# Windowed cross-attention with FFN: some multiplies of v in the last step and the k transfers of the first step change engines

**Trace summary.** One profiled execution on the slowest core, in us unless ns is written; L12 is line 12 of the kernel. 1 busy time (PEld: TensorE's weight loads), 2 busy tenths in 40 slices (PEclk: granted clock), 3 DMA queues, 4 the chain that ended last, 5 costly groups with the idle time before them and its releaser, 6 DMA issues.

```text
span 306.5 us, 9641 instructions
## 1 busy us (share of the span) xinstructions
PE 276.6 (90%) x3869; PEld 186.8 (61%) x3869; DVE 272.6 (89%) x489; ACT 221.3 (72%) x428; POOL 192.1 (63%) x158
## 2 busy tenths in 40 slices
PE   6838896799999999999999999999999999689874
PEld 2324454666686668665776577666866676576731
DVE  5598997899989988999899998999898889999774
ACT  4721469578896997699787988698969876556751
POOL 8800696569466894779567956887668944454120
PEclk9975699999999999999999999999999999999999
DMA  4776516733663176605761376337621654000312
GB/s 131 185 142 44 154 15 93 161 80 26 151 96 80 15 131 124 152 0 53 200 110 58 28 182 90 120 23 140 114 73 12 84 101 88 2 2 0 105 72 103
DMA packets 148549, 27.12 MB, mean 88 GB/s; under 512 B 135569, under 2 KB 139797, under 8 KB 148505
## 3 DMA queue, kind: packets, MB, share of 16 engines
q1 hardware_dynamic: 147640, 25.98, 43.9%
q10 hardware_dynamic: 864, 0.53, 0.8%
HBM read 13.91 MB, written 4.19 MB: 59 GB/s over the span
## 4 chain that ended last, share of the span: by engine, by line
PE 60%; DVE 20%; issue 5%; ACT 5%; POOL 4%; SPq 3%; DMA 2%; POOLq 0%; ACTq 0%; DVEq 0%
PE ps_o L1212 11%; PE ps_s L1167 10%; PE ps_m L1231 7%; PE ps_t L1192 6%; PE ps_m L1244 6%; DVE v_diag L856 4%; PE ps_m L1142 4%; PE ps_m L1133 4%; PE ps_m L1125 4%; PE ps_s L1177 3%; PE ps_s L1159 3%; DVE pt L877 2%; ACT att L682 2%; SPq L398 2%; DVE row_max L862 2%
## 5 line engine op out<-in xcount | busy, mean ns | idle before, releaser
L507 POOL TENSOR_TENSOR probs<-probs,inv_sum 128x1024 f32<-128x1024 f32 x32 | 61.2, 1912 | 30.4 <-DVE inv_sum L873 30.4
L1212 PEld LDWEIGHTS ps_o<-pt,v_diag 128*128 128x128 f16 x1488 | 49.7, 98 | 32.2 <-issue 20.7
L856 DVE TENSOR_SCALAR v_diag<-v_parts,batch_of_row 128x2048 f16<-128x2048 f16 x57 | 62.9, 1129 | 0.0
L1167 PEld LDWEIGHTS ps_s<-k_diag,q_diag 128*128 128x128 f16 x1536 | 56.1, 100 | 9.9 <-issue 2.2
L1212 PE MATMUL ps_o<-pt,v_diag 128*128 128x64 f16 x1488 | 53.6, 193 | 8.0 <-DVE pt L877 4.1
L1167 PE MATMUL ps_s<-k_diag,q_diag 128*128 128x64 f16 x1536 | 57.7, 196 | 0.0
L663 ACT ACTIVATE probs<-ps_s 128x512 f32<-128x512 f32 x64 | 38.2, 596 | 23.2 <-PE ps_s L1177 23.0
L682 ACT ACTIVATE att<-ps_o 32x256 f32<-32x256 f32 x124 | 46.1, 371 | 11.7 <-PE ps_o L1212 10.6
L862 DVE TENSOR_REDUCE row_max<-ps_s 128x16 bf16<-128x512 f32 x64 | 43.1, 673 | 6.9 <-PE ps_s L1167 6.9
L501 POOL TENSOR_TENSOR half_sum<-probs 128x512 f32<-128x512 f32 x32 | 42.7, 1334 | 4.1 <-ACT probs L663 4.0
L877 DVE TENSOR_TENSOR pt<-ps_t,pt 128x512 f16<-128x512 f32 x62 | 41.3, 666 | 0.0
(11 more groups left out here) (134 smaller groups left out, 445.1 us busy)
## 6 DMA issues: line engine op xcount, KB each, us to landing
x_sb<-in_x SPq DMA_DIRECT2D x8, 512.0 KB, 4.0
c_sb<-in_ctx SPq DMA_DIRECT2D x8, 512.0 KB, 4.0
xr_sb<-in_x SPq DMA_DIRECT2D x8, 512.0 KB, 3.9
q_diag<-q_parts SPq DMA_DIRECT2D x120, 32.0 KB, 2.5
k_diag<-k_parts SPq DMA_DIRECT2D x28, 128.0 KB, 2.4
result<-x SPq DMA_DIRECT2D x14, 256.0 KB, 2.5
x<-in_L_ffn_qweight SPq DMA_DIRECT2D x4, 256.0 KB, 4.5
k_diag<-k_parts ACTq DMA_DIRECT2D x4, 128.0 KB, 3.7
```

The costliest lines, as they stand in the source:

```text
L507: pool.tensor_tensor(src, src, inv_sum[:, o % 2, :].unsqueeze(2).broadcast_to([P, CELLS, KB]), ALU.mult).then_inc(normed, 1)
L856: op = dve.tensor_scalar(v_diag[:, :, blocks, :, b, :], src, batch_of_row[:, b:b + 1], None, ALU.mult)
L1167: last = pe.matmul(bank[:, cell:cell + 2 * KB].rearrange("p (b w) -> p b w", b=2), q_diag[:, k // 2, (pr * 2 + qp) * NU // 4 + blk % (NU / ...
L1212: last = pe.matmul(value_banks(at, q // 2)[:, q % 2, cell:cell + 64], v_diag[:, vp, 4 * q + j, half * HH:(half + 1) * HH, :, :] .rearrange ...
```

**Starting point.**

| what | value |
|---|---|
| time, median of 3 | 308.57 us |
| the profiled execution: its own time / its span | 308.39 us / 306.5 us |
| busy in the span: PE, DVE, ACT, POOL | 276.6, 272.6, 221.3, 192.1 us |
| busy from 257 to 278 us (21.0 us, last step): PE, DVE, ACT, POOL | 16.89, 20.64, 11.34, 9.87 us |
| busy from 38 to 55 us (17.0 us, end of the first step): PE, DVE, ACT, POOL | 13.04, 13.56, 13.91, 13.47 us |

**Computes.**

```python
# x, ctx: (32, 64, 512); 8 heads of 8 channels, a window of 16 keys around each position
def attention(x, cond, Wq, bq, Wk, bk, Wv, bv, Wo, bo):
    q, k, v = Wq @ x + bq, Wk @ cond + bk, Wv @ cond + bv
    k, v = pad(k, 8 left, 7 right), pad(v, 8 left, 7 right)
    idx = arange(T)[:, None] + arange(16)[None, :]
    dots = einsum('bhdt,bhdtw->bhtw', q, k[:, :, idx]) * hd ** -0.5
    out = einsum('bhtw,bhdtw->bhdt', softmax(dots), v[:, :, idx])
    return Wo @ out + bo
W = (4-bit weights - zeros) * scales                       # 512 x 512
x = x + attention(layernorm(x), ctx, ...)
x = x + (layernorm(x) @ W + bias)
```

**Patch.** In the last step ACT does three of the eight multiplies into `v_diag`: batches 0 and 1 of part 0 (slots 3 and 4) and batch 0 of part 1 (in `ending`). VectorE keeps the other five, and in slots 3 and 4 it takes the remainder of the probabilities ahead of its multiply. In the first step ACT's queue issues the transfers of `k_diag` for the second step, one pair at the end of slot 5 and one at the end of slot 6, where SyncE's queue issued both behind those of `q_diag`.

```diff
--- before.py
+++ after.py
@@ -244,6 +244,7 @@
         v_rest = sem("v_rest")
         v_diag_ready = sem("v_diag_ready")
         v_diag_first = sem("v_diag_first")
+        v_diag_last = [sem(f"v_diag_last{part}") for part in range(2)]
         scored = sem("scored")
         maxed = sem("maxed")
         shifted = sem("shifted")
@@ -406,8 +407,9 @@
                         load_x(at.shift(2))
                     if nxt and s == 5:
                         spread_q(at.shift(1), 0)
-                        spread_k(sp, at.shift(1), 0)
-                        spread_k(sp, at.shift(1), 1)
+                        if at.k:
+                            spread_k(sp, at.shift(1), 0)
+                            spread_k(sp, at.shift(1), 1)
                     if nxt and more and s == 6:
                         load_c(at.shift(2))
                     if cur and s == 7:
@@ -645,15 +647,15 @@
                 act.activation(v_pairs[:, 0, LEFT:LEFT + T, half], ps_m[half][:, :], ACT.Identity,
                                bias=bv_sb[:, half:half + 1]).then_inc(v_out, 1)
 
-            def first_diagonal(at):
+            def diagonal(at, part, b, signal):
 
                 act.wait_ge(vt_ready, at.after(2, 1))
-                act.wait_ge(valued, at.before(8))
-                blocks = slice(NU // 2, NU)
+                act.wait_ge(valued, at.before(8) - (0 if part else 4))
+                blocks = slice(part * NU // 2, (part + 1) * NU // 2)
                 src = v_parts[at.par][:, :, :].rearrange("p a (u h c) -> p a u h c", h=H, c=HD)[:, :, blocks]
                 for a in range(2):
-                    op = act.activation(v_diag[:, a, blocks, :, 0, :], src[:, a], ACT.Copy, scale=batch_of_row[:, 0:1])
-                op.then_inc(v_diag_first, 1)
+                    op = act.activation(v_diag[:, a, blocks, :, b, :], src[:, a], ACT.Copy, scale=batch_of_row[:, b:b + 1])
+                op.then_inc(signal, 1)
 
             def exp_bank(at, k):
                 act.wait_ge(shifted, at.after(8, k))
@@ -716,7 +718,7 @@
                     if nxt and s in (5, 6):
                         v_half_out(at.shift(1), s - 5)
                     if nxt and s == 6:
-                        first_diagonal(at)
+                        diagonal(at, 1, 0, v_diag_first)
                     if cur and s == 7:
                         take_out(at, 0)
                     if cur:
@@ -726,6 +728,10 @@
                             take_out(st, o)
                     for st, q in lagged(s, TURN_LAG, cur, done, at):
                         main_of_probs(st, q)
+                    if is_last(at) and s in (3, 4):
+                        diagonal(at, 0, s - 3, v_diag_last[0])
+                    if at.k == 0 and s in (5, 6):
+                        spread_k(act, at.shift(1), s - 5)
                     if done and s == 7:
                         norm_x1(at.shift(-1), 0)
                         norm_x1(at.shift(-1), 1)
@@ -736,6 +742,7 @@
                 main_of_probs(last, 1)
                 exp_bank(last, 6)
                 main_of_probs(last, 2)
+                diagonal(last, 1, 0, v_diag_last[1])
                 exp_bank(last, 7)
                 take_out(last, 0)
                 main_of_probs(last, 3)
@@ -846,7 +853,7 @@
 
             def v_diagonals(at, part, batches):
 
-                if batches[0] == 0 or part == 1 and batches[0] == 1:
+                if batches[0] == (1 if part else 2 if is_last(at) else 0):
                     dve.wait_ge(vt_ready, at.after(2, 1))
 
                     dve.wait_ge(valued, at.before(8) - (4 if part == 0 and at.k else 0))
@@ -961,13 +968,16 @@
                     if done and s == 2:
                         turn_v(at, 0)
                         turn_v(at, 1)
-                    if cur and s in (3, 4):
+                    if cur and s in (3, 4) and nxt:
                         v_diagonals(at, 0, range(2 * s - 6, 2 * s - 4))
+                    if is_last(at) and s in (3, 4):
+                        rest_of_probs(at.shift(-1), s + SLOTS - REST_LAG)
+                        v_diagonals(at, 0, range(s - 1, s))
                     for st, o in lagged_octet(s, SUM_LAG, cur, done, at):
                         invert(st, o)
                     if nxt and s == 6:
                         rest_of_v(at.shift(1), 1)
-                    for st, q in lagged(s, REST_LAG, cur, done and s > 1, at):
+                    for st, q in lagged(s, REST_LAG, cur, done and (s == 2 or s > 2 and nxt), at):
                         rest_of_probs(st, q)
                     if cur and s == 7:
                         v_diagonals(at, 1, range(1, 2))
@@ -997,7 +1007,7 @@
             def ending(last, prev):
                 maxima(last, 5)
                 rest_of_probs(last, 0)
-                v_diagonals(last, 1, range(0, 2))
+                v_diagonals(last, 1, range(1, 2))
                 maxima(last, 6)
                 rest_of_probs(last, 1)
                 invert(last, 2)
@@ -1197,7 +1207,9 @@
             def values(at, q):
                 if q in (0, NQ // 2):
                     pe.wait_ge(v_diag_ready, at.after(2, q // (NQ // 2)))
-                if q == NQ // 2 and not is_last(at):
+                if is_last(at) and q in (0, NQ // 2):
+                    pe.wait_ge(v_diag_last[q // (NQ // 2)], 1 if q else 2)
+                elif q == NQ // 2:
                     pe.wait_ge(v_diag_first, at.after(1))
                 pe.wait_ge(p_rest, at.after(8, q))
                 if (at.k > 0 or q >= 2) and not (is_last(at) and q >= 6):
```

**Forecast.** VectorE was taken to bound the last step, with ACT becoming the limit after the change; in the first step PE waits 2.08 us for k_diag. 308.6 - 1.0 (last step) - 0.3 (first step) = 307.3 us, within 305.2 to 309.3.

**Outcome.** New time over old: 1.0095, so slower.

The changed kernel takes 311.5 us (median of 18 runs, 309.21 to 313.71) against 308.38 us (18 runs, 307.99 to 309.31): ratio 1.0095, 95% interval 1.0078 to 1.0112. It is slower by about 3 us, or 1 per cent. Its runs spread over 4.5 us, where those of before spread over 1.3, and the longer ones tend to have the lower mean granted clock (313.71 us at 0.948, 309.21 us at 0.970, but also 310.36 us at 0.953). The profiled execution took 312.98 us, with a span of 311.2 us at a clock of 0.954 (before: 306.5 us at 0.972), so its stretches add up to more than the median's loss.

A forecast was written before the change was run, and what follows sets the result against it.

The forecast's parts named there:

- ACT's queue runs ahead of its engine: First step: a pair's two issues hold ACT's queue about 1.5 us, but partly hide behind work already queued.
- The second pair then lands a few tenths of a us before it did: First step: the second k_diag pair lands slightly earlier, now beside the loads of c and x; 0.3 us gained.
- The strongest way to the other side: Issues stop ACT, pair leaves 1.3 us late, scores start 2 us later, end gains 0.6 us: 310.0 us; slower 0.17.
- In the last step VectorE gives up work off which only 1.0 us is gained: Last step: VectorE sheds at most 3.6 us of multiplies, but ACT becomes the limit, so 1.0 us gained.
- the first hold: Last step: ACT's first multiply starts about 264.2 us and holds the next exponential to about 266.3 us, no earlier than before.
- ACT's price of 6.5 us: Last step: ACT pays two ACTIVATEs of 1.14 us for each of three multiplies, about 6.5 us in all.
- The gain of 1.0 us: Last step: the gain counted after following ACT's and VectorE's queues, 1.0 us instead of 3.6 us.
- VectorE's next remainder of the probabilities: Last step: VectorE's remainders were to come only 0.6 to 1.0 us earlier.

**Why the prediction was wrong.**

The kernel was forecast at 307.3 us, 1.3 us faster, within 305.2 to 309.3 us, and took 311.5 us, 3.1 us slower than before. **The main cause is the second pair of k_diag: ACT's queue issues it earlier, but beside the loads of c and x and the second half of q_diag, and it lands about 2 us later (TensorE starts the second step's scores at 56.03 instead of 53.97 us). TensorE idles 4.13 us for it and is granted the 1.2 GHz level for the next slots, which adds 1.7 us in the profiled execution.** VectorE's row maxima of the scores are then 3.8 us later than before, and still are 200 us on. With only the k_diag transfers moved, and the last step as before, the kernel took 311.87 us against 308.38; with the loads held back until the pair had landed, 308.73 us; with TensorE kept busy by extra products in the wait, 310.54 us. The profiled execution of the whole change took 312.98 us, so its parts add up to more than the median's loss; in that of the moved transfers alone (311.89 us) the low clock added 0.9 us after a wait of the same length.

Point by point:

- *ACT's queue runs ahead of its engine, so the issues partly hide.* Right: the second pair was issued from 49.24 us, while the copy that precedes it in program order started at 50.16 us, and ACT's work was held by about 0.15 us. The Trainium skill's page "Advanced Engine Details and Errata", section "Sequencer Loop", says that the sequencer pushes an engine's instructions into a queue, where they wait, and reads on; the trace agrees, with two ACTIVATEs that stand ahead of the issue in program order still to start when it was made (49.68 and 50.16 us).
- *The second pair then lands a few tenths of a us before it did, now beside the loads: 0.3 us gained.* This is the step that failed. The forecast saw that the order of the transfers changes and gave it no price. On SyncE's queue the four issues of k_diag stood ahead of the loads, and each landed 2.4 us after its issue; moved to ACT's queue, they lost that place, and the last one took 6.1 us. With the loads held back it took 3.0 us. Which of the transfers beside it, the loads or the second half of q_diag, takes most from it stays open. The Trainium skill's page "DMA: Bandwidth & Descriptors", section "Issuing engines are not separate DMA queues", says that transfers run on the same 16 DMA engines and interleave whichever engine issues them; the trace agrees, with the DMA share at 1.01 between 52 and 56 us, while the pair from ACT's queue and the loads from SyncE's were both in flight.
- *The strongest way to the other side: ACT stops, the pair shares the queues with the megabyte of loads, the scores start 2 us later, 310.0 us.* Half of it came: ACT did not stop and the pair left earlier than before, and the sharing alone gave the 2.06 us. That the 2 us fitted was partly luck, since a late issue was to have caused part of it. The time was still 1.5 us short of the measured one: neither the clock nor a loss in the last step was in it.
- *The clock.* The forecast did not speak of it at all. The row maxima lag by 3.77 us from slot 1 of the second step on; 2.06 us of it is the late start and 1.71 us came while the granted clock was 0.50. That the second term goes with the clock is shown by the kernel in which TensorE did extra products during the wait: the clock stayed at 1.00, and a start 1.90 us late gave a lag of 1.88 us. The Trainium skill's page "TensorE: Matmul & The Clock Gate", section "HAM oscillation — how this bites in real kernels", describes a wait for a DMA after which the next matmuls start at the lower level; the trace agrees, with PEclk 0.50 from 56 to 60 us.
- *In the last step VectorE gives up work off which only 1.0 us is gained, because ACT becomes the limit.* ACT did become the limit, and the first hold was placed exactly: less the 3.84 us by which the last step was entered late, ACT's first multiply started at 264.2 us and held the exponential to 266.3 us, as forecast. ACT's price of 6.5 us also came (6.55 us for the three), though six times 1.14 us would be 6.84 us: the two ACTIVATEs of a multiply overlap, 2.18 us for both. The gain of 1.0 us is the second term that was mis-sized. The second multiply, the exponential and the copy into att stand together ahead of TensorE's products, which wait 2.44 us for the copy and start only 0.11 us earlier than before; then the clock halves again. VectorE's next remainder of the probabilities came 0.47 us earlier than before, where 0.6 to 1.0 us was forecast, and the one after it, behind the low clock, 1.06 us later. With three multiplies on ACT and the k_diag transfers as before, the kernel took 308.92 us, 0.5 us slower instead of 1.0 us faster; with extra products in TensorE's wait, which kept the clock at 1.00, 308.06 us, a gain of 0.3 us. With only two multiplies on ACT it took 307.16 us, 1.2 us faster. Of the 1.76 us between three and two, 0.86 us is thus shown to go with the clock.

The parts do not quite add up: 3.5 us for the first step's part and 0.5 us for the last's, against 3.1 us for both. The runs of the whole spread over 4.5 us, and the difference is within that spread; it was not followed further.

**What to carry to other kernels.**

A transfer that moves to another engine's queue also loses its place in the old one: before moving it, list what stood behind it there, and expect those transfers beside it. Holding the others until it has landed takes the loss away, but here it gained nothing over leaving the transfer where it was (308.73 against 308.38 us). Price a new wait of TensorE twice, once for its length and once for the slots after it, which may run at the lower clock (0.9 and 1.7 us here after waits of 4.1 us); extra products that nobody reads tell the two apart. When work moves to an engine with scattered slack, follow its queue up to the instruction that another engine waits for: here two multiplies gained 1.2 us and three lost 0.5 us.

**What the runs showed of the hardware.**

- A wait of TensorE of 2.08 us in the kernel before left the granted clock at 1.00. One of 2.44 us behind ACT's multiplies was followed by 0.50 and 0.66 in the next stretches of 2 us in the whole change, and by 0.50 and 0.71 with three multiplies on ACT alone; a wait of only 0.84 us in the same place was followed by 1.00.
- The same wait does not always cost the same in clock. After waits of 4.13 and 4.11 us the granted clock in the stretches 52 to 56, 56 to 60 and 60 to 64 us was 0.76, 0.50, 0.88 in one execution and 1.00, 0.57, 1.00 in the other, and 1.71 against 0.93 us was lost by it.
- With the k_diag transfers moved alone 5 runs spread over 3.7 us, and with the wait filled by extra products 4 runs spread over 0.4 us. Whether the clock or the landing of the transfers makes the spread is not shown: the extra products hide both.
- The eight issues of the second half of q_diag took SyncE's queue 10.28 us after the change, where they were made beside the pair of k_diag in flight, and 8.07 us before. That the transfers in flight slow the issues was not tested.
